# Score matmuls grouped ahead of 64x64 mask matmuls, and one row maximum and one subtraction over both score banks per unit

## What was changed

In masked layers all four score matmuls are issued first; then four mask matmuls of 64x64 tiles follow in place of two of 128x128. The completion of each bank is signalled behind its mask matmuls. On VectorE the two maxima of 128x512 become one over 128x1024 that waits for both banks, and the two subtractions become one. Both groups of transposes of a unit wait for that one subtraction; the next unit's score matmuls do so for both banks too. The order of work on each engine is otherwise the same.

```diff
@@ -277,8 +277,8 @@
         qkv_ready = signal("qkv_ready")
         ctx_made = sem("ctx_made")
 
-        max_done = signal("max_done", HALVES)
-        shifted_ready = signal("shifted_ready", HALVES)
+        max_done = signal("max_done")
+        shifted_ready = signal("shifted_ready")
         recip_done = signal("recip_done")
         attn_ready = signal("attn_ready")
         residual_done = signal("residual_done")
@@ -684,17 +684,23 @@
                         of_u = slice(64 * u, 64 * u + 64)
                         if exists(n - 1):
 
-                            pe.wait_ge(shifted_ready.sem, shifted_ready.at(n - 1, u + 1))
+                            pe.wait_ge(shifted_ready.sem, shifted_ready.at(n - 1))
                         for b in range(SEQS_OF_PAIR):
                             ins = nc.tensor.matmul(ps_scores[64 * b:64 * b + 64, u, :],
                                                    q_rows[of_u, c, 64 * b:64 * b + 64],
                                                    k_slots[of_u, c, :, 64 * b:64 * b + 64],
                                                    start=True, stop=layer not in MASK)
-                        if layer in MASK:
-                            ins = nc.tensor.matmul(ps_scores[:, u, :], ident_bf[:, :],
-                                                   mask_bias[:, MASK[layer], :].unsqueeze(1).to_broadcast([P, SLOTS, LEN]),
-                                                   start=False, stop=True)
-                        ins.then_inc(scores_ready.sem, 1)
+                        if layer not in MASK:
+                            ins.then_inc(scores_ready.sem, 1)
+                    if layer in MASK:
+
+                        for u in range(HALVES):
+                            of_u = slice(64 * u, 64 * u + 64)
+                            for b in range(SEQS_OF_PAIR):
+                                ins = nc.tensor.matmul(ps_scores[64 * b:64 * b + 64, u, :], ident_bf[of_u, of_u],
+                                                       mask_bias[of_u, MASK[layer], :].unsqueeze(1)
+                                                       .to_broadcast([64, SLOTS, LEN]), start=False, stop=True)
+                            ins.then_inc(scores_ready.sem, 1)
 
                 def project(n):
                     if stream_of(n) == 0:
@@ -795,7 +801,7 @@
                     ins.then_inc(pv_t_ready.sem, 1)
 
                 def transposes(n, u):
-                    pe.wait_ge(shifted_ready.sem, shifted_ready.at(n, u + 1))
+                    pe.wait_ge(shifted_ready.sem, shifted_ready.at(n))
                     if exists(n - 1):
 
                         pe.wait_ge(probs_ready.sem, probs_ready.at(n - 1))
@@ -976,18 +982,17 @@
                                         .rearrange("p n t -> p (n t)"), rope_k[:, PLAIN, :], rope_k[:, ROTATED, :],
                                         ALU.add).then_inc(ctx_k_roped, 1)
 
-                def maximum(n, u):
-                    dve.wait_ge(scores_ready.sem, scores_ready.at(n, u + 1))
-                    v.tensor_reduce(row_max[:, SLOTS * u:SLOTS * (u + 1)],
-                                    ps_scores[:, u, :].rearrange("p (n k) -> p n k", k=LEN),
+                def maximum(n):
+                    dve.wait_ge(scores_ready.sem, scores_ready.at(n))
+                    v.tensor_reduce(row_max[:, :], ps_scores[:, :, :].rearrange("p u (n k) -> p (u n) k", k=LEN),
                                     AX_X, ALU.max).then_inc(max_done.sem, 1)
 
-                def shift(n, u):
-                    dve.wait_ge(max_done.sem, max_done.at(n, u + 1))
-                    v.tensor_tensor(shifted[:, n % 2, u, :].rearrange("p (n k) -> p n k", k=LEN),
-                                    ps_scores[:, u, :].rearrange("p (n k) -> p n k", k=LEN),
-                                    row_max[:, SLOTS * u:SLOTS * (u + 1)].unsqueeze(2)
-                                    .to_broadcast([P, SLOTS, LEN]), ALU.subtract).then_inc(shifted_ready.sem, 1)
+                def shift(n):
+                    dve.wait_ge(max_done.sem, max_done.at(n))
+                    v.tensor_tensor(shifted[:, n % 2, :, :].rearrange("p u (n k) -> p (u n) k", k=LEN),
+                                    ps_scores[:, :, :].rearrange("p u (n k) -> p (u n) k", k=LEN),
+                                    row_max[:, :].unsqueeze(2)
+                                    .to_broadcast([P, HEADS, LEN]), ALU.subtract).then_inc(shifted_ready.sem, 1)
 
                 def normalise(n):
 
@@ -1038,10 +1043,9 @@
                     if j == STREAMS + STREAMS // 2:
                         dve.wait_ge(qo_loaded[L1_CROSS], 16)
                         rotated_weights(Q_ROT, w_qo[:, L1_CROSS, Q_W, :])
-                    for u in range(HALVES):
-                        if exists(j):
-                            maximum(j, u)
-                            shift(j, u)
+                    if exists(j):
+                        maximum(j)
+                        shift(j)
                     if has_mlp(j + MLP_STAGE) and exists(j + VALUES):
                         copy_pv(j + VALUES)
                     if exists(out_n):
```

## The program it belongs to

```python
# one attention of one of the blocks (L2; the others differ in norm, mask, rope and bias)
scores = jnp.einsum('bhqd,bhkd->bhqk', qh, kh) * (1.0 / np.sqrt(D))   # D = 8
scores = scores * mask - (1.0 - mask) * NEG      # only layers 0 self, 2 self and 2 cross
attn = jax.nn.softmax(scores, axis=-1)           # subtracts each row's maximum
out = jnp.einsum('bhqk,bhkd->bhqd', attn, vh)
```

## Baseline

| | |
|---|---|
| median of 3 runs | 416.23 us (415.64 to 417.77) |
| profiled execution | span 416.8 us on the slowest core (core 6); the other cores 400.6 to 407.3 us |
| TensorE busy | 360.6 us (87%), 4188 matmuls |
| TensorE weight loads | 217.3 us (52%) |
| VectorE busy | 275.5 us (66%), 706 instructions |
| ScalarE busy | 221.0 us (53%) |
| GpSimd busy | 156.2 us (37%) |
| chain that ended last | TensorE 59%, VectorE 20%, issue 9%, DMA 4% |
| chain, largest lines | score matmuls L689 17%, transposes L804 8%, row maximum L981 6%, subtraction L987 5%, mask matmuls L694 4% |
| granted TensorE clock, mean of core 6 | 0.925 |

### Profiler output for the unedited kernel

How to read it: one execution, slowest core, us unless ns; L and a number is a source line. 1 busy time by engine, 2 the same in 40 slices (tenths; PEclk the granted TensorE clock), 3 DMA queues, 4 the chain that set the end, 5 groups by cost and what they waited for, 6 DMA issues and landing times.

```text
span 416.8 us, 11259 instructions; the slowest of 8 cores (400.6 to 416.8 us)
## 1 busy us (share of the span) xinstructions
PE 360.6 (87%) x4188; PEld 217.3 (52%) x4188; DVE 275.5 (66%) x706; ACT 221.0 (53%) x511; POOL 156.2 (37%) x440
## 2 busy tenths in 40 slices
PE   2879899978999988788989799999998886699975
PEld 1424445544776765445444344675666543457654
DVE  3225546775889988456877355888898874748730
ACT  2432245443998973442343123688787542459961
POOL 4322233443576561110221112445555642443441
PEclk9997999996999999999999655999999996969996
DMA  7564333654554474455455564323543555544300
GB/s 205 161 193 116 85 78 77 183 122 109 135 136 115 108 160 119 99 134 130 103 131 150 112 162 119 83 76 78 124 99 81 130 133 131 138 95 119 90 15 13
DMA packets 29893, 48.39 MB, mean 116 GB/s; under 512 B 4496, under 2 KB 21520, under 8 KB 29712
## 3 DMA queue, kind: packets, MB, share of 16 engines
q1 hardware_dynamic: 28976, 46.61, 46.0%
q10 hardware_dynamic: 864, 1.06, 1.0%
HBM read 35.07 MB, written 5.24 MB: 97 GB/s over the span
## 4 chain that ended last, share of the span: by engine, by line
PE 59%; DVE 20%; issue 9%; DMA 4%; POOL 3%; ACT 2%; ACTq 1%; DVEq 0%; SPq 0%; POOLq 0%
PE ps_scores L689 17%; PE ps_scores_t L804 8%; DVE row_max L981 6%; DVE shifted L987 5%; PE ps_sums L742 5%; PE ps_hidden L715 4%; PE ps_back L705 4%; PE ps_back L794 4%; PE ps_scores L694 4%; PE ps_wide L833 3%; PE ps_sums L725 3%; DMA causal<-in_c_causal 3%; PE ps_hidden L784 2%; PE ps_wide L761 2%; DMA rope_trig<-in_c_trig 2%
## 5 line engine op out<-in xcount | busy, mean ns | idle before, releaser
L689 PE MATMUL ps_scores<-k_slots,q_rows 64*64 64x512 f32 x448 | 94.5, 664 | 19.5 <-issue 19.4
L981 DVE TENSOR_REDUCE row_max<-ps_scores 128x8 f32<-128x512 f32 x112 | 76.7, 685 | 42.0 <-PE ps_scores L694 23.1
L987 DVE TENSOR_TENSOR shifted<-ps_scores,row_max 128x512 f32<-128x512 f32 x112 | 77.5, 692 | 3.9
L652 ACT ACTIVATE probs<-ps_scores_t 128x512 f32<-128x512 f32 x112 | 61.1, 601 | 9.2 <-PE ps_scores_t L804 8.2
L592 ACT COPY turned<-ps_wide 128x128 f32<-128x128 f32 (+1 forms) x67 | 19.3, 298 | 84.8 <-PE ps_wide L833 84.8
L804 PE MATMUL ps_scores_t<-ident,shifted 64*128 64x64 f32 x896 | 54.0, 243 | 11.5 <-DVE shifted L987 11.4
L804 PEld LDWEIGHTS ps_scores_t<-ident,shifted 64*128 64x128 f32 x896 | 38.2, 144 | 27.2 <-DVE shifted L987 17.3
L742 PE MATMUL ps_sums<-probs,v_ones 128*32 128x64 f32 x1792 | 39.2, 232 | 0.9 <-ACT probs L652 0.7
L689 PEld LDWEIGHTS ps_scores<-k_slots,q_rows 64*64 64x64 f32 x448 | 17.4, 139 | 38.7 <-issue 33.1
L742 PEld LDWEIGHTS ps_sums<-probs,v_ones 128*32 128x32 f32 x1792 | 29.8, 116 | 11.4 <-issue 11.3
L478 POOL TENSOR_TENSOR post_var_eps<-post_mean_var,eps 128x1 f32<-128x1 f32 x16 | 3.4, 212 | 73.6 <-DVE post_mean_var L902 73.6
(11 more groups left out here) (102 smaller groups left out, 588.8 us busy)
## 6 DMA issues: line engine op xcount, KB each, us to landing
k_slots<-k_dram SPq DMA_DIRECT2D x56, 512.0 KB, 5.3
v_ones<-v_rows SPq DMA_DIRECT2D x112, 64.0 KB, 4.3
k_dram<-k_ctx SPq DMA_DIRECT2D x32, 64.0 KB, 3.9
k_dram<-k_self SPq DMA_DIRECT2D x24, 64.0 KB, 2.9
w_mlp<-in_w_mlp SPq DMA_DIRECT2D x3, 512.0 KB, 5.9
k_dram<-zeros SPq DMA_DIRECT2D x2, 512.0 KB, 10.0
rows<-in_rows SPq DMA_DIRECT2D x1, 1024.0 KB, 6.9
w_qo<-in_w_qo SPq DMA_DIRECT2D x7, 128.0 KB, 4.0
```

Source lines behind the costliest of these rows:

```text
L652: nc.scalar.activation(probs[:, b, :, :], ps_scores_t[:, b, :] .rearrange("p (h t) -> p h t", t=LEN), ACT.Exp, scale=SCALE).then_inc(probs ...
L689: ins = nc.tensor.matmul(ps_scores[64 * b:64 * b + 64, u, :], q_rows[of_u, c, 64 * b:64 * b + 64], k_slots[of_u, c, :, 64 * b:64 * b + 64] ...
L981: v.tensor_reduce(row_max[:, SLOTS * u:SLOTS * (u + 1)], ps_scores[:, u, :].rearrange("p (n k) -> p n k", k=LEN), AX_X, ALU.max).then_inc( ...
L987: v.tensor_tensor(shifted[:, n % 2, u, :].rearrange("p (n k) -> p n k", k=LEN), ps_scores[:, u, :].rearrange("p (n k) -> p n k", k=LEN), r ...
```

## Expected

The prediction took a TensorE-VectorE relay to bound each affected unit; 28 + 7 - 5 = 30 us of loss, a third absorbed, left about 20 us: 436 us, range 423 to 448.

## Measured

Slower: a run takes 7.9% more time than it did.

The changed kernel takes 448.34 us (median of 4 runs, 444.02 to 450.12) against 415.94 us (4 runs, 411.67 to 417.77) before: slower, ratio 1.0788 with a 95% interval of 1.0698 to 1.0877, or +32.4 us between the medians. The profiled execution took 450.12 us, with a span of 448.3 us on core 7; the other cores took 438.8 to 447.2 us. All cores are slower: the median core of each die went from 406.8 and 402.6 us to 440.5 and 445.0 us, and its mean granted TensorE clock from 0.955 and 0.950 to 0.892 and 0.883.

What follows compares the result with a forecast made beforehand.

Steps and rivals of the forecast that it cites:

- The size of a wide operation: On VectorE, each maximum or subtraction over both banks was estimated at 1.23 us, 2.5 us a unit instead of 2.8.
- Wait 1.0 us longer: In unmasked units the first transposes would wait 2.5 us after the maximum began instead of 1.48 us.
- "0.5 us" in a masked one: In full-clock masked units the first transposes move from 208.71 to 209.2, 0.5 us a unit in 16 of 24.
- 28 us for the 32 unmasked units: Projection, Q/K/V and second transposes come about 0.9 us later in 32 unmasked units, up to 28 us in all.
- a third is absorbed: Units already waiting for keys or an earlier layer should absorb a third of the 30 us sum, leaving about 20 us.
- 7 us for the waits: Masked units at full clock: TensorE's saved 1.3 us turns into a wait, adding 7 us; eight with MLP work break even.
- 5 us of gain at the lower clock: In the few masked units at half clock TensorE gains about 1.3 us each, 5 us together.
- 1.3 us a masked unit: TensorE's saving on the second pair of score and mask matmuls, expected to become a wait at full clock.
- The way to the other side: Waits fall into existing slack and a third of the saved mask time comes through: 406 us; faster by over 0.5%: chance 0.07.

## Afterwards

### Why the prediction was half right: the waits were seen, the clock behind them was not

The forecast was 436 us, 423 to 448; it came out at 448.34 us, in the direction forecast and just past the edge of the range.

**The main cause.** The one subtraction over both banks holds the first transposes back: they used to start as soon as half 0 was subtracted, and TensorE worked on them, on the projection and on Q/K/V while VectorE did half 1. Without that overlap TensorE stands idle 70.4 us instead of 11.4 us ahead of the transposes, and the granted clock falls behind many of these gaps. Moving that one wait, with the masks grouped and VectorE's narrow operations left alone, was enough: 404.83 us became 459.75 us.

**Where the time went.** Each of the seven layers from its first row maximum to the next layer's first (the seventh to the end), us and granted clock, as means of the eight cores in one profiled execution each. The last column is the changed kernel with matmuls whose result nobody reads put into TensorE's wait ahead of the first transposes (421.83 us in all):

| layer | before | changed | changed, waits filled |
|---|---|---|---|
| 1, masked | 55.0 at 0.94 | 66.2 at 0.84 | 60.2 at 0.96 |
| 2 | 48.8 at 0.97 | 54.7 at 0.91 | 52.6 at 1.00 |
| 3 | 48.0 at 0.98 | 55.0 at 0.91 | 51.0 at 1.00 |
| 4, masked | 51.1 at 0.94 | 54.5 at 0.85 | 48.0 at 1.00 |
| 5, masked | 58.9 at 0.93 | 56.2 at 0.94 | 55.2 at 1.00 |
| 6 | 47.8 at 0.98 | 56.5 at 0.87 | 52.1 at 1.00 |
| 7 | 65.9 at 0.91 | 70.1 at 0.86 | 66.2 at 0.97 |

**The size of a wide operation** was put at 1.23 us from two durations of before; it measured 1.22 us. Right.

**"Wait 1.0 us longer" in an unmasked unit, "0.5 us" in a masked one.** The transposes start 2.5 us behind the maximum in every layer of the changed kernel (2.54 us in a masked unit). Before it was 1.5 us in the second and third layers, which have no mask, and 2.02 us in a masked unit at full clock: right. But a later start of the transposes isn't a longer unit. The sum had 28 us for the 32 unmasked units, some 19 us once a third is absorbed. In the third and the sixth layer, where the clock was near full before, the eight units took 3.0 and 4.3 us longer with the waits filled, 0.4 to 0.5 us a unit, where the sum had 0.9, or 0.6 after absorption. So this term was somewhat too large there. For the whole kernel the direct part stays open: with the waits filled it took 421.83 us, 7.8 us above the kernel before (414.0 us) and 17.0 us above the kernel with the masks grouped alone (404.83 us), but at a clock of 0.99 where those two had 0.95, and neither was run with a fill.

**The masked units** were booked with 7 us for the waits and 5 us of gain at the lower clock. The 7 us stand for 0.5 us in 16 units, which is 8 us, and the other eight units were taken to have MLP work ahead of the transposes; by the code only the last five of the fifth layer have it, which makes 0.5 us in 19 units, 9.5 us. That changes the forecast little. Measured, the three masked layers together took 12 us more than before, nearly all of it in the first (11.2 us), and with the waits filled 1.6 us less than before.

**The step that failed** is the one that used the granted clock as a given: "in the few masked units at half clock TensorE gains about 1.3 us each". The clock was taken over from the trace of before, and only there, as a gain. In fact the change moves it: 0.955 and 0.950 for the median core of the two dies became 0.892 and 0.883. Units with the same work took 6.2 to 6.4 us at full clock and 7.6 us where the lower level (1.2 GHz instead of 2.4 GHz) took part of them. Keeping TensorE busy in the waits with useless work brought the clock to about 0.99 and the time from 448.34 to 421.83 us, a difference of 26.5 us. A unit of the fourth layer at full clock took 6.16 us with and without that useless work, so in that layer the time came back through the clock. In the third and the sixth layer the change added 7.0 and 8.7 us, and with the waits filled 3.0 and 4.3 us of these were left: about half of the loss there came with the lower clock, for which the sum had no loss at all, only the gain of 5 us. How the 26.5 us divides over the whole kernel between clock losses that the change brought and those the kernel had before (at 0.95) is open: the kernel before was not run with a fill.

The Trainium skill says in "TensorE: Matmul & The Clock Gate", section "What's actually happening", that the throttled state is the default and activity releases it. The trace agrees: the same layer ran at 0.83 with TensorE idle in each wait and at 1.00 with the waits filled.

**The masks.** The prediction gave TensorE 1.3 us a masked unit and expected it to turn into a wait. Alone, without VectorE's part, grouping the masks made the kernel faster: 404.83 against 414.08 us, ratio 0.980. The way to the other side, named with 406 us as if these savings came through, is what happens when the VectorE half is left out. With the VectorE half alone (wide operations, masks added as before) the kernel takes 510.84 us, so the mask half saved the full change from much worse.

**Is the merging bad as such?** Not by much. With the masks grouped, one maximum over both banks but a subtraction for each half, the kernel took 409.25 us, ratio 0.9885 to its own kernel before. The first transposes then idle TensorE 1.12 us a masked unit instead of 1.66 us, and the clock stays at 0.95 to 0.97. It is still 4.4 us slower than the masks grouped alone (404.83 us), so merging the maximum gains nothing either; the loss comes when the first transposes must wait for all of the subtraction.

### What to carry to other kernels

Merging two operations of an engine that isn't the bottleneck saves its fixed cost (here 0.3 us a unit, 1.22 us for a wide operation where two narrow ones took 1.38) and takes away the point at which the next engine could start; read in the timeline what that engine would do in the meantime before counting the saving. When a change makes gaps on TensorE, put a term for the granted clock into the sum: cut out single units by their windows and compare equal work at either level. And split a change of two parts before judging it: here one part alone is a 2% gain and the other, alone, a 23% loss.

### What the runs showed of the hardware

- Between 64x64 score matmuls and a 128x128 mask matmul, the load of the mask's weights started only 0.81 us after the last weight load at full clock, and 1.61 us at the lower level; this summed to 43.7 us in 48 loads before. With 64x64 mask tiles it was 8.1 us in 24 waits. Scores and masks of a unit went from 2.73 us to 1.31 us. The Trainium skill states in "TensorEngine Tiling (Array Packing)", section "Key Properties", that changing the tiling mode drains TensorE while changing the tile within a mode does not; the traces agree, and part of the wait moves to the next 128x128 load (0.62 us ahead of L839 in the changed kernel).
- In the changed kernel's fourth layer gaps of 1.66 us on TensorE, one in each unit of 6.2 to 7.6 us, went with the clock falling in every second unit (0.83 over the layer on the slowest core); with one maximum and two subtractions the gaps were 1.12 us and the layer stood at 0.94. TensorE's idle time alone does not give the clock: on the slowest cores it was 56 us at a clock of 0.925 in the kernel before, 79 us at 0.960 with the masks grouped alone, 86 us at 0.799 with the VectorE half alone and 98 us at 0.878 in the changed kernel. What in the pattern of its work lowers the clock, these runs don't show; that filling the waits raises it to 0.99, two of them do.
- Extra TensorE work with no use (546 matmul instructions, 73.6 us busy) made a kernel 26.5 us faster (448.34 to 421.83 us), since it stood in a wait and the clock rose; with 74% more instructions of it (952, 118.9 us busy) the gain was gone (452.61 us), though the clock was 0.99 there too.
